# Cross-attention in split fp32: key maxima spread over the partitions by TensorE transposes

## The chip, the cores and the metric

One core of a Trainium2 chip runs the kernel. The time is the device time of one execution in microseconds (us). TensorE multiplies matrices, VectorE (DVE), ScalarE (ACT) and GpSimd (POOL) do the elementwise work, SyncE (SP) issues the transfers. A weight load of TensorE is shown as its own row, PEld.

## The reference

Eight batches of 512 rows attend over 512 context rows, width 1024, 16 heads of 64.

```python
a = _layer_norm(audio_kv, ln_gamma, ln_beta)
Q, K, V = hidden_states @ Wq.T, a @ Wk.T, a @ Wv.T      # each split into 16 heads
scores = einsum('bhtd,bhsd->bhts', Q, K) * HEAD_DIM ** -0.5
scores = where(mask, scores, -inf)
attn = softmax(scores, axis=-1)
out = einsum('bhts,bhsd->bhtd', attn, V) @ Wo.T
return hidden_states + tanh(gate) * out
```

## The kernel before

**Layout.** The scores lie transposed: the 512 keys in four blocks `s` of 128 partitions, the 512 queries along the free dimension, four PSUM banks `sc`. So the softmax's maximum over the keys is a maximum over partitions. Every fp32 operand of a matmul is split in a high and a low part (`_hi`, `_lo`), and three products (two for scores and values) stand for one.

**Bodies and halves.** `run_bodies` runs 64 bodies `k` (8 batches of 8 head pairs). A body has two halves `h`, one for each head of the pair. On TensorE a half is written in `body`: `scores` (8 matmuls), `values` of the half before (two parts of 4 matmuls, into the bank `pv[0]` or `pv[1]`), `turn_v` in the first half (4 transposes), and two `out_step` (6 matmuls each, of the body two before, into the banks `sc` that the subtraction has freed). Between them stand "fills": the 72 projection matmuls of the next body, handed out by `take(stream, n)` with the counts of the table `FILL`, 36 to a half. The last two bodies of a batch are of kind "prepare" (16 transposes of the context in each half) and "switch" (the first body with the new batch's operands next); the last body of all has no fills.

**The maximum.** `block_maxima` (L717) reduces each 32 x 32 block of the scores, so `mq` holds for every partition the maximum over one block. `group_maxima` (L723) reduces the four key blocks: `m_four[:, 0]` is 128 partitions x 16, where partition 32g + i and column c stand for query 32c + i and the keys of partition group g. ScalarE's `gather_maxima` (L527) copies groups 1 to 3 onto partitions 0 to 31, `key_maxima` (L730) reduces the four there and writes the result to each group (four instructions), and `spread_maxima` (L735) broadcasts and transposes it in 32 x 32 blocks to `m_b`, which `subtract` (L740) takes from the scores, two banks at a time. ScalarE then takes the exponential and the high part, GpSimd the low part `p_lo`.

**Order and waits.** Every engine runs its own list in order; semaphores join them. `out_step(k, h, p)` waits for `sub_done`, the subtraction of the banks that it overwrites; `values(.., i)` for `pl_done`; the scores for `acc_done` and, at a change of batch, `at_done`. On VectorE `q_low(k, 1)` stands between `group_maxima(k, 1)` and `key_maxima(k, 1)`.

Of the kernel before, what the change touches and what calls it, by code (L numbers as in the profile page):

```python
# [11 lines left out]
ALU = mybir.AluOpType  # L12

P = 128
B, T, D = 8, 512, 1024
HD = 64
KT = D // P
# [26 lines left out]
FILL = ((5, 4, 7, 2, 18), (5, 4, 9, 2, 16))  # L44
# [3 lines left out]
def xattn_kernel(nc, xT, ctx, mask, wts, gamma, beta, gate, yT, kept_hi, kept_lo, sums):  # L48
    es = ExitStack()
    with es:  # L50
# [6 lines left out]
        def sem(name):  # L57
# [15 lines left out]

        mq, m_four, m_all = sb("mq", [P, TB, 16]), sb("m_four", [P, 4, 16]), sb("m_all", [P, 16])
# [29 lines left out]
        mq_done, mo_done, mf_done, ma_done, mb_done, sub_done = (  # L104
            sem("mq_done"), sem("mo_done"), sem("mf_done"), sem("ma_done"), sem("mb_done"), sem("sub_done"))
# [15 lines left out]
        s_done = sem("s_done")  # L121
# [17 lines left out]
        groups = [slice(32 * g, 32 * (g + 1)) for g in range(4)]  # L139
# [203 lines left out]
        def _(pe):  # L343
# [14 lines left out]

            def turn_v(k):
                pe.wait_ge(vt_done, k + 1)  # L360
                for s in range(TB):
                    mm = pe.transpose(pj[0][:, 0, s * P:(s + 1) * P], vt[:, s * P:(s + 1) * P], ident[:])  # L362
                mm.then_inc(vtr_done, 1)

            def values(k, h, i):
                if i == 0:
                    ge(pe, oadd_done, k * 2 + h - 1)
                    if h == 0:
                        pe.wait_ge(vl_done, k + 1)
                pe.wait_ge(pl_done, k * 4 + 2 * h + i + 1)  # L370
                for s in (2 * i, 2 * i + 1):
                    w = v_st[:, s, 2 * h:2 * h + 2].rearrange("p a d -> p (a d)")
                    pe.matmul(pv[h][:, 0], w, p_hi[:, s], start=s == 0, stop=False)  # L373
                    mm = pe.matmul(pv[h][:, 0], w, p_lo[:, s], start=False, stop=s == TB - 1)  # L374
                mm.then_inc(pv_done, 1)
# [79 lines left out]
            def body(k, b, j, kind):  # L455
                stream = iter(()) if kind == "last" else projections(k, b, kind)
                for h in range(2):
# [5 lines left out]
                    if isinstance(k, int) and k == 0 and h == 0:  # L463
                        pe.wait_ge(mrow_done, 2)
                        pe.wait_ge(init_done, 5)
# [6 lines left out]
                    if started:  # L472
                        values(*before, 0)
                    take(stream, f[1])
                    if started:
                        values(*before, 1)
                    if h == 0:
                        turn_v(k)
                    take(stream, f[2])
# [4 lines left out]
                    take(stream, f[3] if kind != "prepare" else f[3] + 4)  # L484
# [4 lines left out]
                    take(stream, f[4] if kind != "prepare" else f[4] - 4)  # L489
# [24 lines left out]
        def _(act):  # L514
# [8 lines left out]

            def gather_maxima(k, h):
                act.wait_ge(mo_done, k * 2 + h + 1)
                for c in range(1, 4):
                    act.copy(m_four[groups[0], c], m_four[groups[c], 0]).then_inc(mf_done, 1)  # L527
# [84 lines left out]
            def body(k, b, j, kind):  # L612
# [3 lines left out]
                if not (isinstance(k, int) and k < 2):  # L616
                    o_high(k - 2)
                if kind == "prepare":
                    x_high(k, b, 0, (b + 1) % 2)
# [3 lines left out]
                gather_maxima(k, 0)  # L623
                split_w(b, WV, j + 1)
                if kind == "prepare":
                    for i in range(1, KT // 2):
                        x_high(k, b, i, (b + 1) % 2)
# [13 lines left out]
                if not last:  # L641
                    q_high(k, 0)
                    q_high(k, 1)
                if j == NORM_BODY and b < B - 1:
                    moments(b)
                gather_maxima(k, 1)
                if not last:
                    split_w(b, WQ, j + 2)
# [50 lines left out]
            act.wait_ge(init_done, 5)  # L699
# [14 lines left out]
        def _(dve):  # L714
# [5 lines left out]

            def group_maxima(k, h):
                dve.wait_ge(mq_done, k * 4 + 2 * h + 2)
                dve.tensor_reduce(out=m_four[:, 0], in_=mq[:].rearrange("p s b -> p b s"), op=ALU.max,  # L723
                                  axis=mybir.AxisListType.X).then_inc(mo_done, 1)

            def key_maxima(k, h):
                dve.wait_ge(mo_done, k * 2 + h + 1)
                dve.wait_ge(mf_done, k * 6 + 3 * h + 3)
                for g in range(4):
                    dve.tensor_reduce(out=m_all[groups[g]], in_=m_four[groups[0]].rearrange("p c b -> p b c"), op=ALU.max,  # L730
                                      axis=mybir.AxisListType.X).then_inc(ma_done, 1)

            def spread_maxima(k, h):
                dve.wait_ge(ma_done, k * 8 + 4 * h + 4)
                dve.transpose(m_b[:].rearrange("p (b i) -> p b i", i=32),  # L735
                              m_all[:].rearrange("p (b o) -> p b o", o=1).to_broadcast((P, 16, 32))).then_inc(mb_done, 1)
# [94 lines left out]
            def body(k, b, j, kind):  # L831
# [4 lines left out]
                block_maxima(k, 0, 1)  # L836
                group_maxima(k, 0)
                key_maxima(k, 0)
# [23 lines left out]
                group_maxima(k, 1)  # L862
                if not last:
                    q_low(k, 1)
                key_maxima(k, 1)
# [23 lines left out]

            dve.memset(masked[:], MASKED).then_inc(init_done, 1)  # L890
# [175 lines left out]
```

## Time and profile before

| | us |
|---|---|
| median of three runs (2049.52 to 2052.67) | 2050.16 |
| the profiled execution, its own time | 2052.67 |
| its span, first to last instruction | 2050.5 |
| TensorE busy | 1974.3 |
| VectorE, GpSimd, ScalarE busy | 1712.0, 1514.8, 1207.4 |

Matmuls are pipelined: a row's length overlaps the next, so the cost of one in a stream is the distance between starts. A row's start may lie ahead of the true one where its weight load waited; the next weight load's start then shows it. A wait is written behind the row that ended it, with the releaser's name.

### The profile page before, as it was taken

The page shows a single profiled execution, that of the slowest core. Times are in us where ns is not written, and L with a number is a line of the kernel's source. Part 1 is how long each engine was busy: PE and PEld are TensorE (multiplying, and loading weights), DVE is VectorE, ACT ScalarE, POOL GpSimd, SP SyncE. Part 2 cuts the span into 40 slices and gives each one's busy share as a digit, 9 for nine tenths or more (in the row PEclk, how much of TensorE's full clock was granted, in tenths as well). Part 3 has the DMA queues.
Part 4 walks back from the last instruction along what each step waited for, and adds up shares of the span by engine and source line. Part 5 has one row for each costly group of instructions (what it writes and reads, how often), then busy time and mean ns, then how long its engine had stood idle before and what let it go on. Part 6 is the DMA issues. An engine that isn't in the chain of part 4 may idle for free.

```text
span 2050.5 us, 26170 instructions
## 1 busy us (share of the span) xinstructions
PE 1974.3 (96%) x8704; PEld 1586.6 (77%) x8704; DVE 1712.0 (83%) x2460; ACT 1207.4 (59%) x1978; POOL 1514.8 (74%) x837
## 2 busy tenths in 40 slices
PE   6899989999999999999999999999999999999995
PEld 4688768888788877888778887888778888788874
DVE  7689768898789978889788897899878898888885
ACT  4766755557555575555755567555575557655552
POOL 6899986669856787767876678666885768865764
PEclk9999999999999999999999999999999999999998
DMA  6567544544355443554345443364443553354331
GB/s 244 195 236 247 188 155 161 212 176 155 124 197 182 154 155 129 205 186 167 118 153 196 178 166 125 133 241 161 148 148 126 214 191 136 124 181 152 134 116 63
DMA packets 137221, 342.00 MB, mean 167 GB/s; under 512 B 56576, under 2 KB 57600, under 8 KB 136192
## 3 DMA queue, kind: packets, MB, share of 16 engines
q1 hardware_dynamic: 137088, 340.33, 47.3%
q8 instruction: 70, 1.15, 0.2%
q14 instruction: 63, 0.52, 0.1%
HBM read 288.89 MB, written 51.38 MB: 166 GB/s over the span
## 4 chain that ended last, share of the span: by engine, by line
PE 82%; POOL 9%; DVE 3%; ACT 2%; issue 1%; DMA 1%; SPq 0%; POOLq 0%; ACTq 0%; DVEq 0%
PE pj L429 15%; PE pj L433 15%; PE pj L431 15%; PE sc L381 6%; PE sc L385 5%; PE sc L382 5%; PE pv L373 5%; PE pv L374 5%; PE sc L355 5%; PE sc L356 5%; POOL a_lo L972 4%; POOL p_lo L938 2%; PE pj L362 1%; PE sc L448 1%; POOL prob L942 1%
## 5 line engine op out<-in xcount | busy, mean ns | idle before, releaser
L938 POOL TENSOR_TENSOR p_lo<-prob,p_hi 128x1024 fp32r<-128x1024 f32 x256 | 613.7, 2407 | 199.3 <-ACT p_hi L547 199.1
L429 PE MATMUL pj<-a_hi,w_hi 128*128 128x512 f32 x1024 | 402.3, 393 | 5.1 <-DVE v_st L762 2.2
L433 PE MATMUL pj<-a_hi,w_lo 128*128 128x512 f32 x1024 | 400.6, 391 | 0.0
L431 PE MATMUL pj<-a_lo,w_hi 128*128 128x512 f32 x1024 | 400.2, 391 | 0.0
L717 DVE TRANSPOSE_TENSOR_REDUCE mq<-sc 128x32 f32<-128x1024 f32 x256 | 304.7, 1228 | 99.6 <-PE sc L356 98.9
L785 DVE SCALAR_TENSOR_TENSOR xy<-sc,tg_b,xy 128x1024 f32<-128x1024 f32 x256 | 321.3, 1273 | 51.5 <-PE sc L385 45.4
L542 ACT ACTIVATE prob<-prob 128x1024 f32<-128x1024 f32 x256 | 271.6, 1061 | 138.6 <-DVE prob L740 138.3
L942 POOL TENSOR_TENSOR prob<-prob 128x1024 f32<-128x1024 f32 x128 | 307.0, 2399 | 0.0
L740 DVE TENSOR_TENSOR prob<-sc,m_b 128x1024 f32<-128x1024 f32 x256 | 301.5, 1219 | 4.5
L949 POOL TENSOR_TENSOR r_b<-o,r_b 128x512 f32<-128x512 f32 x64 | 83.9, 1312 | 262.3 <-DVE r_b L757 261.8
L547 ACT CAST p_hi<-prob 128x1024 fp32r<-128x1024 f32 x256 | 269.5, 1053 | 3.4
L381 PE MATMUL sc<-o_hi,w_hi 128*128 128x512 f32 x512 | 217.2, 424 | 19.0 <-DVE prob L740 10.9
L429 PEld LDWEIGHTS pj<-a_hi,w_hi 128*128 128x128 f32 x1024 | 192.7, 188 | 50.0 <-POOL a_lo L972 4.4
L431 PEld LDWEIGHTS pj<-a_lo,w_hi 128*128 128x128 f32 x1024 | 192.6, 188 | 41.2
L433 PEld LDWEIGHTS pj<-a_hi,w_lo 128*128 128x128 f32 x1024 | 192.5, 188 | 41.2
L373 PE MATMUL pv<-p_hi,v_st 128*128 128x512 f32 x512 | 201.3, 393 | 16.9 <-POOL p_lo L938 16.9
L429 PE MATMUL pj<-x_hi,w_hi 128*128 128x512 f32 x512 | 208.4, 407 | 6.1 <-issue 2.9
L553 ACT CAST qt<-pj 64x512 fp32r<-64x512 f32 x128 | 74.4, 581 | 232.5 <-PE sc L356 208.7
L355 PE MATMUL sc<-qt,kt 128*128 128x512 f32 x512 | 201.2, 393 | 6.7 <-DVE kt L773 4.2
L385 PE MATMUL sc<-o_lo,w_hi 128*128 128x512 f32 x512 | 204.4, 399 | 0.1
L382 PE MATMUL sc<-o_hi,w_lo 128*128 128x512 f32 x512 | 203.4, 397 | 0.0
L431 PE MATMUL pj<-x_lo,w_hi 128*128 128x512 f32 x512 | 202.2, 395 | 0.0
(82 smaller groups left out, 3696.3 us busy)
## 6 DMA issues: line engine op xcount, KB each, us to landing
w_hi<-kept_hi SPq DMA_DIRECT2D x225, 512.0 KB, 3.7
w_lo<-kept_lo SPq DMA_DIRECT2D x225, 512.0 KB, 4.6
cx<-in_ctx SPq DMA_DIRECT2D x32, 512.0 KB, 6.7
xy<-in_xT SPq DMA_DIRECT2D x32, 512.0 KB, 6.7
kept_hi<-w_hi SPq DMA_DIRECT2D x32, 512.0 KB, 5.5
kept_lo<-w_lo SPq DMA_DIRECT2D x32, 512.0 KB, 6.2
out_y<-xy SPq DMA_DIRECT2D x7, 2048.0 KB, 9.8
w_raw<-in_wq SPq DMA_DIRECT2D x8, 512.0 KB, 4.9
```

The source lines that it names most:

```text
L355: pe.matmul(sc[:, s], kt[:, h, 0, cols], qt[:, h, 0], start=True, stop=False)
L373: pe.matmul(pv[h][:, 0], w, p_hi[:, s], start=s == 0, stop=False)
L381: pe.matmul(dst, w_hi[:, slot, cols], o_hi[:], start=True, stop=False)
L382: pe.matmul(dst, w_lo[:, slot, cols], o_hi[:], start=False, stop=False)
L385: mm = pe.matmul(dst, w_hi[:, slot, cols], o_lo[:], start=False, stop=True)
L429: pe.matmul(dst[:, 0], w_hi[:, w, cols], s_hi[:, i], start=i == 0, stop=False)
L431: pe.matmul(dst[:, 0], w_hi[:, w, cols], s_lo[:, i], start=False, stop=False)
L433: mm = pe.matmul(dst[:, 0], w_lo[:, w, cols], s_hi[:, i], start=False, stop=i == KT - 1)
L717: dve.tensor_reduce(out=mq[:, 2 * i:2 * i + 2], in_=sc[:, 2 * i:2 * i + 2].rearrange("p s (b j) -> p s b j", j=32), op=ALU.max, axis=mybir ...
L785: dve.scalar_tensor_tensor(out=y, in0=sc[:, 2 * where:2 * where + 2], scalar=tg_b[:, bass.ds(parity, 1)], in1=y, op0=ALU.mult, op1=ALU.add ...
L938: pool.tensor_tensor(p_lo[:, 2 * i:2 * i + 2], prob[:, h, 2 * i:2 * i + 2], f32(p_hi[:, 2 * i:2 * i + 2]), ALU.subtract).then_inc(pl_done, 1)
L942: pool.tensor_tensor(prob[:, h, 0:2], prob[:, h, 0:2], prob[:, h, 2:4], ALU.add).then_inc(sum_done, 1)
```

## The change

The three copies of ScalarE go. `key_maxima` is now the reduction of the four key blocks (into `m_cols`, whose other columns are zero). TensorE transposes `m_cols` into the free first columns of `pv[h]` (`maxima_turned`): 16 partitions (the query blocks) now hold 4 x 32 values in a row. `group_maxima` reduces the four groups there in two instructions, the second of which writes its result four times (`m_rows`, 16 x 128). TensorE transposes that back (`maxima_back`) behind the first, and `spread_maxima` reads it from PSUM. `FILL` has one entry more, for the fills between the two transposes and behind them. The wait for `oadd_done` moves from `values` to the first transpose, two start-up memsets are added, `split_w` comes ahead of all four `x_high` in a "prepare" body, and `moments` between the two `q_high`.

```diff
@@ -41,7 +41,7 @@
 MASK_BODY, NORM_BODY = 2, 5
 
 
-FILL = ((5, 4, 7, 2, 18), (5, 4, 9, 2, 16))
+FILL = ((5, 5, 2, 2, 2, 20), (5, 5, 2, 2, 2, 20))
 assert all(sum(f) == 3 * KT * 3 // 2 for f in FILL)
 
 
@@ -70,8 +70,8 @@
         prob = sb("prob", [P, 2, TB, T])
         p_hi, p_lo = sb("p_hi", [P, TB, T], F32R), sb("p_lo", [P, TB, T], F32R)
         m_b, r_b = sb("m_b", [P, T]), sb("r_b", [P, T])
-
-        mq, m_four, m_all = sb("mq", [P, TB, 16]), sb("m_four", [P, 4, 16]), sb("m_all", [P, 16])
+        mq, m_cols, m_rows = sb("mq", [P, TB, 16]), sb("m_cols", [P, P]), sb("m_rows", [P, 4, 32])
+        m_two = sb("m_two", [P, 64])
         rq, r_four = sb("rq", [P, 2, 16]), sb("r_four", [P, 4, 16])
         r_sum, r_inv = sb("r_sum", [P, 16]), sb("r_inv", [P, 16])
         o_tmp, o32 = sb("o_tmp", [P, T]), sb("o32", [P, T])
@@ -356,6 +355,15 @@
                         mm = pe.matmul(sc[:, s], kt[:, h, 1, cols], qt[:, h, 1], start=False, stop=True)
                     mm.then_inc(s_done, 1)
 
+            def maxima_turned(k, h):
+                pe.wait_ge(mc_done, k * 2 + h + 1)
+                ge(pe, oadd_done, k * 2 + h - 1)
+                pe.transpose(pv[h][:, 0, 0:P], m_cols[:], ident[:]).then_inc(mf_done, 1)
+
+            def maxima_back(k, h):
+                pe.wait_ge(mr_done, k * 2 + h + 1)
+                pe.transpose(pv[h][:, 0, P:2 * P], m_rows[:].rearrange("p c i -> p (c i)"), ident[:]).then_inc(mt_done, 1)
+
             def turn_v(k):
                 pe.wait_ge(vt_done, k + 1)
                 for s in range(TB):
@@ -363,10 +371,8 @@
                 mm.then_inc(vtr_done, 1)
 
             def values(k, h, i):
-                if i == 0:
-                    ge(pe, oadd_done, k * 2 + h - 1)
-                    if h == 0:
-                        pe.wait_ge(vl_done, k + 1)
+                if i == 0 and h == 0:
+                    pe.wait_ge(vl_done, k + 1)
                 pe.wait_ge(pl_done, k * 4 + 2 * h + i + 1)
                 for s in (2 * i, 2 * i + 1):
                     w = v_st[:, s, 2 * h:2 * h + 2].rearrange("p a d -> p (a d)")
@@ -471,22 +477,25 @@
                     started = h or not (isinstance(k, int) and k == 0)
                     if started:
                         values(*before, 0)
+                    maxima_turned(k, h)
                     take(stream, f[1])
+                    maxima_back(k, h)
+                    take(stream, f[2])
                     if started:
                         values(*before, 1)
                     if h == 0:
                         turn_v(k)
-                    take(stream, f[2])
+                    take(stream, f[3])
                     out_step(k, h, 0, kind)
                     if kind == "prepare":
                         turn_ctx(k, b, 4 * h)
                         turn_ctx(k, b, 4 * h + 1)
-                    take(stream, f[3] if kind != "prepare" else f[3] + 4)
+                    take(stream, f[4] if kind != "prepare" else f[4] + 4)
                     out_step(k, h, 1, kind)
                     if kind == "prepare":
                         turn_ctx(k, b, 4 * h + 2)
                         turn_ctx(k, b, 4 * h + 3)
-                    take(stream, f[4] if kind != "prepare" else f[4] - 4)
+                    take(stream, f[5] if kind != "prepare" else f[5] - 4)
 
             def drain():
                 k = LAST + 1
@@ -521,11 +530,6 @@
                 ge(act, w_out[slot], 32 * PAIRS if slot != kind else 32 * pair)
                 act.copy(w_hi[:, slot], w_raw[:, m % 2]).then_inc(whi_done, 1)
 
-            def gather_maxima(k, h):
-                act.wait_ge(mo_done, k * 2 + h + 1)
-                for c in range(1, 4):
-                    act.copy(m_four[groups[0], c], m_four[groups[c], 0]).then_inc(mf_done, 1)
-
             def copy_vt(k):
                 act.wait_ge(v_done, k + 1)
                 ge(act, vtr_done, k)
@@ -615,16 +619,13 @@
                 copy_vt(k)
                 if not (isinstance(k, int) and k < 2):
                     o_high(k - 2)
+                split_w(b, WV, j + 1)
                 if kind == "prepare":
-                    x_high(k, b, 0, (b + 1) % 2)
+                    for i in range(KT // 2):
+                        x_high(k, b, i, (b + 1) % 2)
                 if kind == "switch":
                     for i in range(KT // 2, KT):
                         a_high(k, b, i)
-                gather_maxima(k, 0)
-                split_w(b, WV, j + 1)
-                if kind == "prepare":
-                    for i in range(1, KT // 2):
-                        x_high(k, b, i, (b + 1) % 2)
                 if begun:
                     o_move(k - 1, 1)
                 exp(k, 0, 0)
@@ -640,11 +641,9 @@
                     a_float(b, 3)
                 if not last:
                     q_high(k, 0)
+                    if j == NORM_BODY and b < B - 1:
+                        moments(b)
                     q_high(k, 1)
-                if j == NORM_BODY and b < B - 1:
-                    moments(b)
-                gather_maxima(k, 1)
-                if not last:
                     split_w(b, WQ, j + 2)
                 if kind == "prepare":
                     split_w(b, WO, PAIRS - 1, WQ)
@@ -718,22 +717,24 @@
                     "p s (b j) -> p s b j", j=32), op=ALU.max, axis=mybir.AxisListType.X,
                     apply_transpose=True).then_inc(mq_done, 1)
 
+            def key_maxima(k, h):
+                dve.wait_ge(mq_done, k * 4 + 2 * h + 2)
+                dve.tensor_reduce(out=m_cols[:, 0:16], in_=mq[:].rearrange("p s b -> p b s"), op=ALU.max,
+                                  axis=mybir.AxisListType.X).then_inc(mc_done, 1)
+
             def group_maxima(k, h):
-                dve.wait_ge(mq_done, k * 4 + 2 * h + 2)
-                dve.tensor_reduce(out=m_four[:, 0], in_=mq[:].rearrange("p s b -> p b s"), op=ALU.max,
-                                  axis=mybir.AxisListType.X).then_inc(mo_done, 1)
-
-            def key_maxima(k, h):
-                dve.wait_ge(mo_done, k * 2 + h + 1)
-                dve.wait_ge(mf_done, k * 6 + 3 * h + 3)
-                for g in range(4):
-                    dve.tensor_reduce(out=m_all[groups[g]], in_=m_four[groups[0]].rearrange("p c b -> p b c"), op=ALU.max,
-                                      axis=mybir.AxisListType.X).then_inc(ma_done, 1)
+                dve.wait_ge(mf_done, k * 2 + h + 1)
+                dve.tensor_reduce(out=m_two[0:16], in_=pv[h][0:16, 0, 0:P].rearrange("p (a i) -> p i a", a=2),
+                                  op=ALU.max, axis=mybir.AxisListType.X).then_inc(mg_done, 1)
+                dve.wait_ge(mg_done, k * 2 + h + 1)
+                dve.tensor_reduce(out=m_rows[0:16], in_=m_two[0:16].rearrange("p (o a i) -> p o i a", o=1, a=2).to_broadcast(
+                    (16, 4, 32, 2)), op=ALU.max, axis=mybir.AxisListType.X).then_inc(mr_done, 1)
 
             def spread_maxima(k, h):
-                dve.wait_ge(ma_done, k * 8 + 4 * h + 4)
+                dve.wait_ge(mt_done, k * 2 + h + 1)
                 dve.transpose(m_b[:].rearrange("p (b i) -> p b i", i=32),
-                              m_all[:].rearrange("p (b o) -> p b o", o=1).to_broadcast((P, 16, 32))).then_inc(mb_done, 1)
+                              pv[h][:, 0, P:P + 16].rearrange("p (b o) -> p b o", o=1).to_broadcast((P, 16, 32))
+                              ).then_inc(mb_done, 1)
 
             def subtract(k, h, i):
                 dve.wait_ge(mb_done, k * 2 + h + 1)
@@ -834,8 +835,8 @@
                 stats = {} if b == B - 1 else ROW_STATS
                 block_maxima(k, 0, 0)
                 block_maxima(k, 0, 1)
+                key_maxima(k, 0)
                 group_maxima(k, 0)
-                key_maxima(k, 0)
                 spread_maxima(k, 0)
                 subtract(k, 0, 0)
                 subtract(k, 0, 1)
@@ -859,10 +860,10 @@
                     q_low(k, 0)
                 block_maxima(k, 1, 0)
                 block_maxima(k, 1, 1)
-                group_maxima(k, 1)
+                key_maxima(k, 1)
                 if not last:
                     q_low(k, 1)
-                key_maxima(k, 1)
+                group_maxima(k, 1)
                 spread_maxima(k, 1)
                 subtract(k, 1, 0)
                 subtract(k, 1, 1)
@@ -887,6 +888,8 @@
                 for n in range(TB):
                     accumulate(k, 2, n, n, n % 2, (B - 1) % 2)
 
+            dve.memset(m_cols[:], 0.0).then_inc(init_done, 1)
+            dve.memset(m_rows[:], 0.0).then_inc(init_done, 1)
             dve.memset(masked[:], MASKED).then_inc(init_done, 1)
             dve.memset(eps[:], EPS).then_inc(eps_done, 1)
             dve.memset(m_b[:], 0.0).then_inc(row_done, 1)
```

TensorE, second half of the body k = 3: from the middle of `values(3, 0, 0)` (pv<-p_hi) to the start of `values(3, 0, 1)`. Before:

```order
L373 MATMUL pv<-p_hi,v_st 128x512
L374 MATMUL pv<-p_lo,v_st 128x512
L433 MATMUL pj<-a_hi,w_lo 128x512
L429 MATMUL pj<-a_hi,w_hi 128x512
L431 MATMUL pj<-a_lo,w_hi 128x512
L433 MATMUL pj<-a_hi,w_lo 128x512
L373 MATMUL pv<-p_hi,v_st 128x512
```

Now:

```order
L379 MATMUL pv<-p_hi,v_st 128x512
L380 MATMUL pv<-p_lo,v_st 128x512
L361 MATMUL pv<-ident,m_cols 128x128
L439 MATMUL pj<-a_hi,w_lo 128x512
L435 MATMUL pj<-a_hi,w_hi 128x512
L437 MATMUL pj<-a_lo,w_hi 128x512
L439 MATMUL pj<-a_hi,w_lo 128x512
L435 MATMUL pj<-a_hi,w_hi 128x512
L365 MATMUL pv<-ident,m_rows 128x128
L437 MATMUL pj<-a_lo,w_hi 128x512
L439 MATMUL pj<-a_hi,w_lo 128x512
L379 MATMUL pv<-p_hi,v_st 128x512
```

Two transposes stand in the row, with five fills between them, and three fills more are ahead of the second part of `values`.

TensorE, the same half: from the end of `values(3, 0, 1)` to the first matmul of `out_step` (sc<-o_hi,w_hi). Before:

```order
L374 MATMUL pv<-p_lo,v_st 128x512
L429 MATMUL pj<-a_hi,w_hi 128x512
L431 MATMUL pj<-a_lo,w_hi 128x512
L433 MATMUL pj<-a_hi,w_lo 128x512
L429 MATMUL pj<-a_hi,w_hi 128x512
L431 MATMUL pj<-a_lo,w_hi 128x512
L433 MATMUL pj<-a_hi,w_lo 128x512
L429 MATMUL pj<-a_hi,w_hi 128x512
L431 MATMUL pj<-a_lo,w_hi 128x512
L433 MATMUL pj<-a_hi,w_lo 128x512
L381 MATMUL sc<-o_hi,w_hi 128x512
```

Now:

```order
L379 MATMUL pv<-p_hi,v_st 128x512
L380 MATMUL pv<-p_lo,v_st 128x512
L435 MATMUL pj<-a_hi,w_hi 128x512
L437 MATMUL pj<-a_lo,w_hi 128x512
L387 MATMUL sc<-o_hi,w_hi 128x512
```

Seven of the nine fills have gone from here. From the scores to `out_step` there are 14 fills where there were 18; in a first half 14 where there were 16.

VectorE, second half of the body k = 2 (qt<-pj,qt is `q_low`). Before:

```order
L717 TENSOR_REDUCE mq<-sc 128x32 x2
L723 TENSOR_REDUCE m_four<-mq 128x16
L768 TENSOR_TENSOR qt<-pj,qt 64x512
L730 TENSOR_REDUCE m_all<-m_four 32x16 x4
L735 STREAM_TRANSPOSE m_b<-m_all 128x512
L740 TENSOR_TENSOR prob<-sc,m_b 128x1024 x2
```

Now:

```order
L716 TENSOR_REDUCE mq<-sc 128x32 x2
L722 TENSOR_REDUCE m_cols<-mq 128x16
L769 TENSOR_TENSOR qt<-pj,qt 64x512
L727 TENSOR_REDUCE m_two<-pv 16x64
L730 TENSOR_REDUCE m_rows<-m_two 16x128
L735 STREAM_TRANSPOSE m_b<-pv 128x512
L741 TENSOR_TENSOR prob<-sc,m_b 128x1024 x2
```

`q_low` stands at the same place, now between the reduction that feeds the first transpose and the one that reads it; in the first half nothing stands there.

## Rows read from the trace of the kernel before

**Rows 1.** The page's first part: busy us, share of the span and instructions of each engine.
```profile
PE 1974.3 (96%) x8704; PEld 1586.6 (77%) x8704; DVE 1712.0 (83%) x2460; ACT 1207.4 (59%) x1978; POOL 1514.8 (74%) x837
```

**Rows 2.** Stretches of the span: length, each engine's busy time, granted clock, DMA share, GB/s.
```profile
215.00:290.00 75.00, 66.68 (x287) 51.34 (x285) 50.42 (x72) 50.36 (x83) 74.49 (x46) 0.95 0.46 162
290.00:1995.00 1705.00, 1687.52 (x7502) 1362.23 (x7500) 1454.64 (x2086) 1006.61 (x1667) 1232.01 (x681) 1.00 0.46 163
```

**Rows 3.** TensorE's timeline, two halves: start us, us, engine, line, operation, out<-in, shapes, count.
```profile
1040.46 0.39 PE L429 MATMUL pj<-x_hi,w_hi 128*128 128x512 f32 x1
...
1055.69 0.39 PE L429 MATMUL pj<-a_hi,w_hi 128*128 128x512 f32 x1
...
1061.36 0.39 PE L433 MATMUL pj<-a_hi,w_lo 128*128 128x512 f32 x1
...
1070.47 0.39 PE L429 MATMUL pj<-x_hi,w_hi 128*128 128x512 f32 x1
```

**Rows 4.** Weight loads around both halves' first output step; in brackets the idle time and its releaser.
```profile
1046.51 0.19 PEld L382 LDWEIGHTS sc<-o_hi,w_lo 128*128 128x128 f32 x1
...
1061.63 0.19 PEld L381 LDWEIGHTS sc<-o_hi,w_hi 128*128 128x128 f32 x1 [0.31 <-DVE prob L740]
1061.74 0.19 PEld L382 LDWEIGHTS sc<-o_hi,w_lo 128*128 128x128 f32 x1
```

**Rows 5.** VectorE's timeline in the second half that begins at 1055.69.
```profile
1057.40 0.26 DVE L723 TENSOR_REDUCE m_four<-mq 128x16 f32<-128x64 f32 x1
1057.69 0.69 DVE L768 TENSOR_TENSOR qt<-pj,qt 64x512 fp32r<-64x512 f32 x1
...
1059.61 0.71 DVE L735 STREAM_TRANSPOSE m_b<-m_all 128x512 f32<-128x512 f32 x1
1060.36 2.35 DVE L740 TENSOR_TENSOR prob<-sc,m_b 128x1024 f32<-128x1024 f32 x2
```

**Rows 6.** Who waited for whom, whole span: us in total, times, longest us.
```profile
PEld sc L381 <- DVE prob L740: 47.6, 115, 4.4
```

**Rows 7.** TensorE's timeline around the four transposes of V in the first half.
```profile
1044.09 0.39 PE L374 MATMUL pv<-p_lo,v_st 128*128 128x512 f32 x1
1044.32 0.60 PE L362 MATMUL pj<-ident,vt 128*128 128x128 f32 x4
...
1044.99 0.40 PE L431 MATMUL pj<-x_lo,w_hi 128*128 128x512 f32 x1
```

**Rows 8.** Groups by form, whole span: count | busy us, mean ns of one | idle before, releaser.
```profile
L717 DVE TRANSPOSE_TENSOR_REDUCE mq<-sc 128x32 f32<-128x1024 f32 x256 | 304.7, 1228 | 99.6 <-PE sc L356 98.9
...
L730 DVE TENSOR_REDUCE m_all<-m_four 32x16 f32<-32x64 f32 x512 | 131.4, 257 | 77.9 <-ACT m_four L527 61.7
...
L746 DVE TRANSPOSE_TENSOR_REDUCE rq<-prob 128x16 f32<-128x512 f32 x128 | 89.9, 703 | 8.5 <-POOL prob L944 6.6
...
L527 ACT COPY m_four<-m_four 32x16 f32<-32x16 f32 x384 | 77.9, 203 | 172.9 <-DVE m_four L723 166.4
...
L362 PE MATMUL pj<-ident,vt 128*128 128x128 f32 x256 | 38.2, 271 | 0.0
...
L723 DVE TENSOR_REDUCE m_four<-mq 128x16 f32<-128x64 f32 x128 | 34.1, 266 | 4.4
...
L829 DVE BATCH_NORM_AGGREGATE mv<-bn 128x2 f32<-128x12 f32 x32 | 3.4, 168 | 0.8
```

**Rows 9.** Timeline at one change of batch, rows of three engines.
```profile
1008.36 0.19 PEld L429 LDWEIGHTS pj<-x_hi,w_hi 128*128 128x128 f32 x1 [0.89 <-issue]
...
1011.66 1.11 DVE L730 TENSOR_REDUCE m_all<-m_four 32x16 f32<-32x64 f32 x4 [1.96 <-ACT m_four L527]
...
1028.65 0.50 PE L373 MATMUL pv<-p_hi,v_st 128*128 128x512 f32 x1 [1.42 <-POOL p_lo L938]
```

**Rows 10.** TensorE's waits from 45 to 105 us and from 215 to 290 us.
```profile
PE sc L355 <- DVE kt L773: 4.2, 2, 2.1
...
PE pv L373 <- POOL p_lo L938: 5.7, 3, 2.6
```

More of the change, by code:

```diff
@@ L103, in xattn_kernel @@
         init_done, row_done, mask_done, mrow_done = sem("init_done"), sem("row_done"), sem("mask_done"), sem("mrow_done")
-        mq_done, mo_done, mf_done, ma_done, mb_done, sub_done = (
-            sem("mq_done"), sem("mo_done"), sem("mf_done"), sem("ma_done"), sem("mb_done"), sem("sub_done"))
+        mq_done, mc_done, mg_done, mr_done, mb_done, sub_done = (
+            sem("mq_done"), sem("mc_done"), sem("mg_done"), sem("mr_done"), sem("mb_done"), sem("sub_done"))
         rq_done, rsum_done, rinv_done, rb_done = sem("rq_done"), sem("rsum_done"), sem("rinv_done"), sem("rb_done")
@@ L119, in xattn_kernel @@
         rstd_done, z_done, xlp_done, alp_done = sem("rstd_done"), sem("z_done"), sem("xlp_done"), sem("alp_done")
-        s_done = sem("s_done")
+        s_done, mf_done, mt_done = sem("s_done"), sem("mf_done"), sem("mt_done")
         vtr_done, pv_done, op_done = sem("vtr_done"), sem("pv_done"), sem("op_done")
@@ L138, in xattn_kernel @@
         halves = (slice(0, HD), slice(HD, P))
-        groups = [slice(32 * g, 32 * (g + 1)) for g in range(4)]
         def splits(b, kind, pair):
@@ L464, in body @@
                         pe.wait_ge(mrow_done, 2)
-                        pe.wait_ge(init_done, 5)
+                        pe.wait_ge(init_done, 7)
                     if j == 0 and h == 0 and not (isinstance(k, int) and k == 0):
@@ L698, in _ @@
             act.copy(w_hi[:, WV], w_raw[:, 0]).then_inc(whi_done, 1)
-            act.wait_ge(init_done, 5)
+            act.wait_ge(init_done, 7)
             mask_rows(-1, -1)
```

## The prediction

> **What bounds the kernel now.** I read the busy times first, then the stretches, then the waits, and last the timeline of one ordinary pair of half-bodies. TensorE is busy for 1974.3 of 2050.5 us [rows 1]. The stretches show where it is not [rows 2]: from 290 to 1995 us, some 56 of the 64 bodies, it idles 1705.0 - 1687.5 = 17.5 us in all, at a granted clock of 1.00. From 215 to 290 us it idles 75.0 - 66.7 = 8.3 us. The rest lies in the first two hundred microseconds and in the drain. So hardly anything is left to win on this engine, and whatever is put on it, or makes it wait once per half, counts 128 times.
>
> An ordinary body is two halves. I measure each from its first fill (the first projection matmul behind the scores). The first half starts at 1040.46 and the second at 1055.69, the next body at 1070.47 [rows 3]: 15.23 and 14.78 us. Both hold 64 matmuls of 512 columns; the first has the four transposes of V besides. From 1055.69 to 1061.36 there are 25 steps of one matmul, so one costs 0.227 us (the 391 ns of a record overlap the next); the 38 matmuls from 1061.74 to 1070.47 step by 0.230 us.
>
> The one wait in such a half stands ahead of `out_step(.., 0, ..)`: its weight load stands idle 0.31 us and starts at 1061.63, and the load after it starts at 1061.74, when the first matmul really begins [rows 4]. VectorE's first subtraction releases it [rows 5]: the two take 2.35 us from 1060.36, each about 1.22 long with 0.09 of overlap between them, so the first ends at 1061.58 and the load follows 0.05 later. 115 such waits sum to 47.6 us of the load row [rows 6]; the matmul itself is late by only about 0.11 us, since its load is no longer hidden. Fills and maxima are in balance there: without the wait the matmul would come at 1061.36 + 0.23 = 1061.59.
>
> **TensorE: two transposes more per half.** 256 are added. A single one between two long matmuls does not occur before; chains of four do. From 1044.09 to 1044.99 lie two long steps (0.45) and four transposes: 0.45 / 4 = 0.11 us each [rows 7]. I take 0.11 also for one alone, since in the chain each already pays for one exposed load; the ends are 0.06 (128 columns at the step of 512) and 0.27 (its recorded length, rows 8). That is 0.22 us per half, 28 us in all, were nothing else changed. The Trainium skill (TensorE: Matmul & The Clock Gate, "Part 4: PE-mode transpose") gives about 275 ns for a 128x128 transpose inside a kernel; the 271 ns of the record agree as a latency. As occupancy, 256 of them would be an estimated 70 us instead of 28; the step of 0.11 us speaks against that reading.
>
> **VectorE and ScalarE: the way to the maximum.** Before, in the second half: `m_four` ends at 1.97 us (1057.66), ScalarE's three copies run beside `q_low`, then four `m_all`, `m_b` from 3.92 and the subtraction from 4.67 [rows 5]. Now the copies (77.9 us of ScalarE, which is idle 41% of the time) and the four reductions (131.4 us of VectorE) go [rows 8]. In their place stands a chain that goes to TensorE and back twice. Its unseen links are two reductions on 16 partitions, of 128 elements out of PSUM and of 256 with a repeated operand. Nearest rows: 0.17 us for 12 elements, 0.266 for 64, 0.703 for 512, 1.228 for 1024 out of PSUM [rows 8]. These lie on a line of about 1 ns per element above 0.20 us, so I take 0.36 and 0.46, with 0.03 of the first for PSUM. Ends: 0.17 and 0.70 for each. By the Trainium skill (VectorE: DVE Perf Modes, "The TRN2 errata") they would be (120 + 128) and (58 + 256) cycles at 0.96 GHz, an estimated 0.26 and 0.33 us, 0.23 less for the pair, which would bring the total near 2104 us. The same rule makes 0.13 us of the 64-element reduction, whose row has 0.266, so the trace does not agree at this size.
>
> The links between engines come from rows: 0.06 us from a VectorE end to TensorE's load, 0.11 until the matmul when that load was not hidden, 0.04 between dependent VectorE instructions, and 0.31 from a transpose's start to the VectorE instruction that reads it (0.27 of record and 0.04).
>
> **Second half, new.** `q_low(k,1)` now stands between `key_maxima` and `group_maxima`: it ends at 2.69, long after the first transpose, so `m_two` starts at 2.73. 2.73 + 0.36 + 0.04 + 0.46 = 3.59; the load of the second transpose at 3.65, the transpose at 3.76; `m_b` from 4.07 to 4.81 (0.71, and 0.03 for PSUM); the first subtraction from 4.85 to 6.07; the output step's load at 6.13, its matmul at 6.24. Before it was at 6.05. TensorE itself would be there at 3.76 + 0.11 + 6 x 0.227 + 2 x 0.227 = 5.68, so it stands still for 0.56 us, and 0.37 us ahead of the second transpose (own pace 2.14 + 0.11 + 5 x 0.227 = 3.39).
> The larger part comes behind: the table puts 14 fills ahead of that step where 18 stood, so 42 matmuls follow it, not 38. 6.24 + 42 x 0.2297 = 15.89, against 14.78: **+1.11 us**.
>
> **First half, new.** No `q_low` stands in the chain. `m_cols` ends at 1.98, where `m_four` does in either half, the load goes at 2.04, the transpose at 2.14, `m_two` starts at 2.45, `m_rows` ends at 3.31; second transpose 3.48, `m_b` 3.79 to 4.53, subtraction 4.57 to 5.79, the output step's matmul at 5.96, 0.09 us earlier than its 6.05 of before (1046.51 less 1040.46, rows 3 and 4). TensorE's own pace, 3.48 + 0.11 + 6 x 0.227 + 0.45 + 2 x 0.227 = 5.86, is nearly that. Ahead stand 14 fills, not 16: 42 matmuls behind it and not 40, 2 x 0.23 = 0.46. Together **+0.37 us**.
>
> **The sum.** An ordinary body costs 1.48 us more; bodies 2 to 62, less the last two of each of the first seven batches, make 47: 69.6 us. The first halves of the seven "prepare" bodies: 7 x 0.37 = 2.6.
> The three halves around each change of batch go by another engine. There TensorE waits for `vt` (listed as issue), then for the first subtraction, which comes late since VectorE waited 1.96 us for ScalarE's copies, and 1.42 us for GpSimd's `p_lo`, which stands behind eight `a_lo` [rows 9]. GpSimd's chain runs from the subtraction of the "prepare" second half (0.19 later now) to `values(.., 1)` of the "switch" second half; behind that come 48 matmuls, not 51 (-0.69). I take -0.5 us per change of batch, -3.5. If TensorE were the bound there too, it would be up to +2.6 each, +18; that is the other end.
> Bodies 0 and 1: +1 (waits of up to 2.1 us for `kt` absorb some of it, rows 10). In batch 0, whose last bodies wait 5.7 us for `p_lo` [rows 10], -1. The freed copies and memsets: 0, since neither engine is waited for there, and the last body has nothing to hide the chain behind, but it is as long as before within 0.1.
> 69.6 + 2.6 - 3.5 + 1 - 1 = +68.7 us, on the profiled execution's 2052.67: 2121.4. That execution is 2.5 us above the median of the three, so I predict 2119 us.
>
> **Rivals.**
> 1. Cheap maxima. The two reductions at their lower end (0.17 each) shorten the chain by 0.48 us: both output steps at 5.87 (the second transpose can't come before 3.39), a body +1.0, the total 2097. For it: 16 partitions of 128. Against: `m_all` ran on 32 partitions and took 257 ns, `m_four` on 128 took 266 [rows 8], so fewer partitions save nothing. To fall to the bare transposes (second half +0.11, body +0.22, 2060) the chain would have to be 1.04 us shorter than 6.24; the two reductions are only 0.82 of it.
> 2. Dear maxima. With 0.70 each the chain grows by 0.58, a body costs 2.6, and the total is 2178; with repeated reads that cost twice (0.26 more) it is 2145. Also for it: the first transpose is queued on TensorE behind `values(.., 0)`, so where `p_lo` is late the maxima are late too, which VectorE's old chain was not.
> 3. The other side: not slower. The gather copies stand behind ScalarE's four `a_high` at each change of batch and no longer do. If this relief took away all of TensorE's idle time from 215 to 1995 us, 25.8 us, while the transposes stayed hidden as in the bare case (+10), the time would be 2035. It decides once an ordinary body costs under 0.5 us more; against it stand the four fills moved behind the output step, which alone are 0.92.
>
> **How the numbers follow.** The forecast, 2104 to 2136 us by the pair of reductions at 0.6 to 1.0 us: 0.68. The cheap side, 2056 to 2104: 0.16. The dear side, over 2136, with the changes of batch at their upper end among it: 0.12. Not slower: 0.04. The range goes into both neighbours, 2090 to 2141. A difference of 0.2% (4 us) is about what the measurement can tell from none: faster 0.03, within it 0.02, slower 0.95.
>
> **What would show it.** In the profile after: matmul groups `pv<-ident,m_cols` and `pv<-ident,m_rows`, 128 each; `m_two` near 0.36 and `m_rows` near 0.46 us; ordinary halves of 15.6 and 15.9 us; a wait of the output step's load for the subtraction above 0.6 us in second halves; a wait of the `m_rows` transpose for VectorE in second halves only; ScalarE's busy time down by some 78 us and VectorE's by about 22 (131.4 less 128 x 0.82 and 128 x 0.03 for the spreads out of PSUM). It is wrong if the second halves stay near 15.0 (the chain hidden), if the `m_cols` transpose waits in ordinary bodies for longer than 0.1 us, or if the waits for `p_lo` at the change of batch are gone while the time there still grows.

## The result, and the profile after

The changed kernel takes 2085.03 us (median of 4 runs, 2083.68 to 2085.34) against 2050.80 before (4 runs): a ratio of 1.0165, 95% interval 1.0147 to 1.0182. It is slower by 34 us. I had forecast 2119 us, slower by 68.5, with a range of 2090 to 2141: the sign held, the size was double what came, and the time lies below the range.

The page's first part, and its chain, of the kernel after [rows 1 for before]:

```profile
span 2082.2 us, 25979 instructions
PE 2015.6 (97%) x8960; PEld 1586.7 (76%) x8960; DVE 1672.4 (80%) x2206; ACT 1129.5 (54%) x1594; POOL 1513.7 (73%) x837
...
PE 75%; POOL 10%; DVE 7%; ACT 5%; issue 2%; DMA 1%; SPq 0%; POOLq 0%; ACTq 0%
```

VectorE lost 39.6 us of work, ScalarE 77.9 (its copies, to the tenth), TensorE gained 41.3 us of busy time, and the span grew by 31.7. Two engines were relieved and the third, which sets the time, got more.

VectorE's timeline, one ordinary body after. Its first half begins at 1053.67 (first fill), its second at 1069.02 and the next body at 1084.61, by the rows of TensorE further down:

```profile
1055.37 0.27 DVE L722 TENSOR_REDUCE m_cols<-mq 128x16 f32<-128x64 f32 x1
1056.06 0.28 DVE L727 TENSOR_REDUCE m_two<-pv 16x64 f32<-16x128 f32 x1 [0.42 <-PE pv L361]
1056.37 0.42 DVE L730 TENSOR_REDUCE m_rows<-m_two 16x128 f32<-16x256 f32 x1
1057.34 0.72 DVE L735 STREAM_TRANSPOSE m_b<-pv 128x512 f32<-128x512 f32 x1 [0.55 <-PE pv L365]
1058.09 2.35 DVE L741 TENSOR_TENSOR prob<-sc,m_b 128x1024 f32<-128x1024 f32 x2
...
1070.73 0.26 DVE L722 TENSOR_REDUCE m_cols<-mq 128x16 f32<-128x64 f32 x1
1071.02 0.69 DVE L769 TENSOR_TENSOR qt<-pj,qt 64x512 fp32r<-64x512 f32 x1
1071.75 0.28 DVE L727 TENSOR_REDUCE m_two<-pv 16x64 f32<-16x128 f32 x1
1072.06 0.42 DVE L730 TENSOR_REDUCE m_rows<-m_two 16x128 f32<-16x256 f32 x1
1072.90 0.72 DVE L735 STREAM_TRANSPOSE m_b<-pv 128x512 f32<-128x512 f32 x1 [0.42 <-PE pv L365]
1073.65 2.35 DVE L741 TENSOR_TENSOR prob<-sc,m_b 128x1024 f32<-128x1024 f32 x2
```

The subtraction starts at 4.42 us of the first half and 4.63 of the second, where it was at 4.67 before [rows 5]. So the way over TensorE is no longer than the way over ScalarE. And still the kernel is slower. TensorE's rows of the same body show where (L387 is the first matmul of the output step; L361 and L365 are the two transposes):

```profile
1053.67 0.40 PE L435 MATMUL pj<-x_hi,w_hi 128*128 128x512 f32 x1
...
1069.02 0.39 PE L435 MATMUL pj<-a_hi,w_hi 128*128 128x512 f32 x1
...
1074.33 0.39 PE L437 MATMUL pj<-a_lo,w_hi 128*128 128x512 f32 x1
1074.93 0.50 PE L387 MATMUL sc<-o_hi,w_hi 128*128 128x512 f32 x1 [0.21 <-DVE prob L741]
...
1084.61 0.39 PE L435 MATMUL pj<-x_hi,w_hi 128*128 128x512 f32 x1
```

and its weight loads (below: the load row), where a wait is seen in full. The matmul behind is late by less, since a part of the load would have been hidden [rows 4 for before]:

```profile
1055.69 0.14 PEld L361 LDWEIGHTS pv<-ident,m_cols 128*128 128x128 f32 x1 [0.23 <-DVE m_cols L722]
...
1056.84 0.14 PEld L365 LDWEIGHTS pv<-ident,m_rows 128*128 128x128 f32 x1
...
1059.37 0.19 PEld L387 LDWEIGHTS sc<-o_hi,w_hi 128*128 128x128 f32 x1 [0.21 <-DVE prob L741]
1059.47 0.19 PEld L388 LDWEIGHTS sc<-o_hi,w_lo 128*128 128x128 f32 x1
...
1071.04 0.14 PEld L361 LDWEIGHTS pv<-ident,m_cols 128*128 128x128 f32 x1 [0.25 <-DVE m_cols L722]
...
1072.53 0.14 PEld L365 LDWEIGHTS pv<-ident,m_rows 128*128 128x128 f32 x1 [0.43 <-DVE m_rows L730]
...
1074.93 0.19 PEld L387 LDWEIGHTS sc<-o_hi,w_hi 128*128 128x128 f32 x1 [0.65 <-DVE prob L741]
1075.04 0.19 PEld L388 LDWEIGHTS sc<-o_hi,w_lo 128*128 128x128 f32 x1
```

In the second half the output step's matmul really starts at 1075.04, 6.02 us, as early as before (6.05), but TensorE has done four fills fewer by then and has four more to come. From there to 1084.61 lie 42 matmuls in 9.57 us. In the first half it starts at 5.80.

The spans taken apart at the start of the last scores matmul, the one ahead of each half's first fill (us, the two profiled executions). Body 8, the first behind batch 0, stands by itself, since it holds a part of the wait at that change of batch:

| part | before | after | difference |
|---|---|---|---|
| up to the last of the first scores | 45.1 | 46.2 | +1.1 |
| bodies 0 and 1 | 55.7 | 53.4 | -2.2 |
| last two bodies of batch 0 | 77.6 | 74.1 | -3.5 |
| body 8 | 31.9 | 30.9 | -1.0 |
| 46 ordinary first halves | 700.7 | 705.9 | +5.1 (0.11 each) |
| 46 ordinary second halves | 679.5 | 716.7 | +37.2 (0.81 each) |
| six later changes of batch, 4 halves each | 401.6 | 398.8 | -2.9 |
| last body and what follows | 58.6 | 56.3 | -2.3 |

Nearly all of the loss is in one place: the second half of every ordinary body.

### The profile page after: what moved, and what is told of

It is laid out like the page before. It is cut to its first block, busy times and chain, and to the rows that moved or that the text cites. A ratio compares the mean times of both kernels' runs of the same rounds, so it can differ in the third digit from the quotient of the medians.

```text
span 2082.2 us, 25979 instructions
## 1 busy us (share of the span) xinstructions
PE 2015.6 (97%) x8960; PEld 1586.7 (76%) x8960; DVE 1672.4 (80%) x2206; ACT 1129.5 (54%) x1594; POOL 1513.7 (73%) x837
## 4 chain that ended last, share of the span: by engine, by line
PE 75%; POOL 10%; DVE 7%; ACT 5%; issue 2%; DMA 1%; SPq 0%; POOLq 0%; ACTq 0%
PE pj L435 13%; PE pj L439 13%; PE pj L437 13%; PE sc L387 5%; PE sc L354 5%; PE sc L355 5%; PE sc L391 5%; PE sc L388 5%; PE pv L379 4%; PE pv L380 4%; POOL a_lo L975 4%; DVE prob L741 3%; POOL p_lo L941 2%; DVE m_b L735 2%; PE pv L365 1%
## 5 line engine op out<-in xcount | busy, mean ns | idle before, releaser
L439 PE MATMUL pj<-a_hi,w_lo 128*128 128x512 f32 x1024 | 406.4, 397 | 0.0
L437 PE MATMUL pj<-a_lo,w_hi 128*128 128x512 f32 x1024 | 404.9, 395 | 0.0
L786 DVE SCALAR_TENSOR_TENSOR xy<-sc,tg_b,xy 128x1024 f32<-128x1024 f32 x256 | 320.9, 1272 | 37.2 <-PE sc L391 31.9
L570 ACT COPY o_tmp<-pv 64x512 f32<-64x512 f32 x128 | 74.2, 580 | 504.8 <-PE pv L380 504.8
L387 PE MATMUL sc<-o_hi,w_hi 128*128 128x512 f32 x512 | 212.0, 414 | 18.8 <-DVE prob L741 12.0
L439 PE MATMUL pj<-x_hi,w_lo 128*128 128x512 f32 x512 | 207.4, 405 | 0.0
L437 PE MATMUL pj<-x_lo,w_hi 128*128 128x512 f32 x512 | 206.4, 403 | 0.0
```

Of the source, the lines that this page charges most:

```text
L387: pe.matmul(dst, w_hi[:, slot, cols], o_hi[:], start=True, stop=False)
L437: pe.matmul(dst[:, 0], w_hi[:, w, cols], s_lo[:, i], start=False, stop=False)
L439: mm = pe.matmul(dst[:, 0], w_lo[:, w, cols], s_hi[:, i], start=False, stop=i == KT - 1)
L786: dve.scalar_tensor_tensor(out=y, in0=sc[:, 2 * where:2 * where + 2], scalar=tg_b[:, bass.ds(parity, 1)], in1=y, op0=ALU.mult, op1=ALU.add ...
```

## Experiments

**The table in the second half.** Theory A: the maximum's new way is fine, the table puts too few fills ahead of the wait. Theory B: VectorE's way delays whatever follows it.

```diff
-FILL = ((5, 5, 2, 2, 2, 20), (5, 5, 2, 2, 2, 20))
+FILL = ((5, 5, 2, 2, 2, 20), (5, 5, 2, 4, 2, 18))
```

> The changed kernel with two fills of the second half moved from behind the output steps to ahead of the first one: FILL second row (5, 5, 2, 4, 2, 18), 16 fills ahead of the wait for the subtraction and not 14. Theory A (the loss is the table: the way to the maximum ends at 6.02 us of an ordinary second half and TensorE stands there with nothing to do from 5.54 on): two fills cost 0.45 us and fit into that wait, a second half falls from 15.59 to about 15.14 us, the kernel by 46 to 48 times 0.45, from 2085 to about 2064 us. Theory B (VectorE's longer way to the maximum delays everything behind it, whatever TensorE does meanwhile): no change, 2085.

Measured 2064.16 us, ratio to the kernel before 1.0055 (1.0040 to 1.0070). An ordinary second half fell from 15.58 to 15.12 us (716.7 and 695.4 us over 46).

```diff
+FILL = ((5, 5, 2, 2, 2, 20), (5, 5, 2, 6, 2, 16))
```

> The changed kernel with FILL second row (5, 5, 2, 6, 2, 16): 18 fills ahead of the wait, as many as the kernel before had. Theory A: TensorE's own pace reaches the output step at 6.45 us, behind the subtraction (6.02), the wait is gone and a second half takes 6.45 + 38 x 0.228 = 15.1 us; the same 2063 to 2065 us as with 16, a plateau. Theory B: 2085.

Measured 2060.95 us, ratio 1.0034 (1.0020 to 1.0049). The waits of this run, us in total, times, longest:

```profile
PEld pv L361 <- DVE m_cols L722: 33.3, 120, 1.4
PEld pv L365 <- DVE m_rows L730: 28.5, 64, 1.0
PEld sc L387 <- DVE prob L741: 14.7, 62, 1.6
```

against 33.9, 28.3 and 48.8 us in the changed kernel, whose third row is

```profile
PEld sc L387 <- DVE prob L741: 48.8, 117, 1.3
```

Theory A is borne out and B is not: moving two and four fills ahead takes 21 and 24 us off the median, and 1.1 and 1.3% off the ratio. The plateau between 16 and 18 is there within 3 us, and 2.4 of them lie in the ordinary second halves (695.4 and 693.0 us), where the load is still a little late with 16.

**The same table in the kernel before.** If the table alone is the loss, it must cost the old maximum as much.

```diff
-FILL = ((5, 4, 7, 2, 18), (5, 4, 9, 2, 16))
+FILL = ((5, 4, 5, 2, 20), (5, 4, 5, 2, 20))
```

> The kernel before, its maximum untouched (ScalarE's copies, no transposes), with only the counts changed to the new ones ahead of the output step: FILL (5, 4, 5, 2, 20) in both rows, 14 fills and not 16 and 18. Theory A: the matmul behind the subtraction stays at 6.05 us and 2 and 4 fills more stand behind it: halves of 15.69 and 15.70 us, a body +1.38, the kernel 2051 + 47 x 1.38 + 3 = about 2119 us. Theory B (the counts cost little, the transposes and VectorE's way do it): within 10 us of 2051.

Measured 2117.39 us, ratio 1.0315 (1.0299 to 1.0330). Its load row at the output step of a second half, which begins at 1090.19, shows a wait of 1.22 us where [rows 4] have 0.31; in first halves it is 0.76. The load after it, where the matmul really begins, is at 6.05 us as before:

```profile
1096.13 0.19 PEld L381 LDWEIGHTS sc<-o_hi,w_hi 128*128 128x128 f32 x1 [1.22 <-DVE prob L740]
1096.24 0.19 PEld L382 LDWEIGHTS sc<-o_hi,w_lo 128*128 128x128 f32 x1
```

Its ordinary halves take 15.67 and 15.67 us, forecast 15.69 and 15.70. So with equal counts ahead of the wait, the new way to the maximum is the better one by 32 us (2117 and 2085): the change holds a gain and a larger loss.

**The bare transposes.** The identity is transposed twice per half in the kernel before; nobody reads the result.

```diff
+            def two_more(k, h, where):
+                if where == 0:
+                    ge(pe, oadd_done, k * 2 + h - 1)
+                pe.transpose(pv[h][:, 0, where * P:(where + 1) * P], ident[:], ident[:])
...
                         values(*before, 0)
+                    two_more(k, h, 0)
                     take(stream, f[1])
+                    two_more(k, h, 1)
```

> The kernel before with two transposes of the identity added per half on TensorE (into the free bank pv[h], nobody reads them, they wait for nothing), behind the first part of values and ahead of the second: the bare price of the 256 transposes. Theory A: 0.11 us each; but 0.11 per half is taken back, since the output step then comes on its own pace at 6.12 us where it waited until 6.05; 128 x 0.07 to 0.11 us, about 2060 to 2065. Full price, nothing taken back: 2079. Occupancy by their recorded 0.27 us: 2105 or more.

Measured 2066.52 us, ratio 1.0065 (1.0049 to 1.0081), 13 us for 256. TensorE's timeline of this run:

```profile
1050.88 0.39 PE L379 MATMUL pv<-p_lo,v_st 128*128 128x512 f32 x1
1051.11 0.27 PE L362 MATMUL pv<-ident 128*128 128x128 f32 x1
1051.13 0.47 PE L438 MATMUL pj<-x_hi,w_lo 128*128 128x512 f32 x1
1051.45 0.39 PE L434 MATMUL pj<-x_hi,w_hi 128*128 128x512 f32 x1
1051.68 0.40 PE L436 MATMUL pj<-x_lo,w_hi 128*128 128x512 f32 x1
```

From 1050.88 to 1051.45 lie two long matmuls (0.454) and a transpose: 0.12 us for one alone, whose record says 0.27. Occupancy by the record's length would be 0.27 each and 70 us in all, against 13 measured, and is ruled out as a price in a stream. The 275 ns that the Trainium skill gives for such a transpose inside a kernel (TensorE: Matmul & The Clock Gate, "Part 4: PE-mode transpose") is near the record's length and is not that price.

An ordinary half grew by 0.13 us. That is the difference of two things. In a second half the last fill ahead of the output step starts 0.29 us later than before (medians, 5.953 against 5.667 us), which is 0.14 for each transpose: the 0.12 us, and the matmuls behind it, which step at up to 236 ns for a while. And the wait ahead of the output step, 0.16 us of it visible (the matmul at 6.05, TensorE's own pace 5.67 + 0.23), went away: TensorE's own work stood in its place.

**`q_low` out of the chain.** The trace shows the second transpose's load idle for 0.43 us in each second half, behind `q_low`. Is that a loss?

```diff
                 key_maxima(k, 1)
+                group_maxima(k, 1)
                 if not last:
                     q_low(k, 1)
-                group_maxima(k, 1)
```

> The changed kernel with q_low(k, 1) moved behind group_maxima(k, 1) on VectorE, table unchanged. The second transpose of a second half waited for m_rows (load idle 0.43 us) because q_low stood ahead of it. Theory A (the wait that counts is the one for the subtraction): the transpose no longer waits, but the way to the maximum gets only some 0.1 to 0.2 us shorter, since q_low now lies in VectorE's wait for the second transpose and ends 0.1 us behind it; 47 x 0.1 to 0.2, about 2076 to 2080 us. Theory C (each wait on TensorE costs what it shows, 0.43 less the part that a load hides, 0.24, and the same again at the output step): 2062 or less.

Measured 2084.86 us, ratio 1.0156 (1.0140 to 1.0171): nothing, against 1.0165 of the changed kernel, and less than the 5 to 9 us I had given it. VectorE in this run, in a second half that begins at 1068.01 (its `m_cols` at 1.71 as in the others):

```profile
1069.72 0.27 DVE L722 TENSOR_REDUCE m_cols<-mq 128x16 f32<-128x64 f32 x1
1070.41 0.28 DVE L727 TENSOR_REDUCE m_two<-pv 16x64 f32<-16x128 f32 x1 [0.42 <-PE pv L361]
1070.72 0.42 DVE L730 TENSOR_REDUCE m_rows<-m_two 16x128 f32<-16x256 f32 x1
1071.17 0.69 DVE L769 TENSOR_TENSOR qt<-pj,qt 64x512 fp32r<-64x512 f32 x1
1071.90 0.72 DVE L735 STREAM_TRANSPOSE m_b<-pv 128x512 f32<-128x512 f32 x1
```

and two rows of who waited for whom in the same run:

```profile
PEld sc L387 <- DVE prob L741: 61.8, 117, 1.6
...
PEld pv L365 <- DVE m_rows L730: 2.0, 2, 1.0
```

The spread begins at 3.89 us, where it was at 3.88: `q_low` has only gone from one side of the transpose to the other, on the same engine. The waits show the transpose's gone (28.3 to 2.0) and the one for the subtraction longer by 13 us; TensorE arrives earlier and leaves at the same time. Theory C, that each wait shown is worth its time, falls.

The same edit where no later wait is left, with the table of 18:

> As before, with FILL second row (5, 5, 2, 6, 2, 16), so that no wait for the subtraction is left in a second half. Now the time of a second half is TensorE's own pace, and the wait at the second transpose (0.24 us beyond the hidden load) is taken off it in full: theory A says 53 x 0.24, from 2061 to about 2048 us. If the transpose's wait is not on TensorE's path either, no change from 2061.

Measured 2051.91 us, ratio 0.9996 (0.9987 to 1.0006), against 1.0034 with the table alone: now it is worth 8 to 9 us (ratios and medians), 0.21 per ordinary second half (693.0 to 683.2 us over 46), somewhat less than the 13 forecast. This version is level with the kernel before.

**A sixth fill ahead of the first transpose.**

```diff
+FILL = ((6, 5, 1, 4, 2, 18), (6, 5, 1, 6, 2, 16))
```

> As the last, with a sixth fill ahead of the first transpose, so that its load no longer waits for m_cols (0.25 us idle, 0.05 to 0.08 of it visible), and 18 and 20 fills... in all 16 and 18 ahead of the output step: FILL (6, 5, 1, 4, 2, 18), (6, 5, 1, 6, 2, 16). Theory A: ordinary halves at TensorE's own pace, 14.56 + 0.24 and 15.01 + 0.24 us, nothing idle but the changes of batch, which the new way already shortened by some 8 us: about 2042 to 2046 us, below the kernel before (2050 to 2053). If single transposes cost more by themselves (0.16 each as they show in the changed kernel, wait or not): 2055.

The counts ahead of the output step are 16 and 18; "18 and 20" in that text is a slip. So in a first half the edit does two things: the sixth fill, and two fills from behind the output step to ahead of it (14 became 16). In a second half it does the first alone (18 stay). Measured 2047.61 us (8 runs), ratio 0.9976 (0.9966 to 0.9986): faster than the kernel before by 0.24%, and the fastest version here; a little less fast than forecast. Its waits, the same rows as above:

```profile
PEld sc L387 <- DVE prob L741: 11.5, 52, 1.6
PEld pv L361 <- DVE m_cols L722: 4.4, 5, 1.4
...
PEld pv L365 <- DVE m_rows L730: 2.0, 2, 1.0
```

Its ordinary halves take 15.27 and 14.85 us, where TensorE's own work would be 15.25 and 14.80 by my sum; before they were 15.23 and 14.77. It is the rest of the program, -9.5 us in the same table of parts, that makes it faster.

Against the run before, all of the gain within ordinary bodies lies in first halves (706.0 to 702.3 us over 46), and which of the two edits brought it is not separated. The second halves took 683.2 and 683.0: the sixth fill took the waits for `m_cols` off the load row (33.6 to 4.4 us in both kinds of half together) and gained nothing there, since the first transpose and with it the subtraction came 0.18 us later and the output step's load waited again (0.18 us, where it had been on time). It is the lesson of `q_low` once more.

**ScalarE's order.** With the order of `split_w`, `x_high` and `moments` of the kernel before:

> As the last, with ScalarE's order as in the kernel before (one x_high ahead of split_w, moments behind both q_high): that part of the change undone. Expected: no difference from e7, within 2 us, since ScalarE is waited for by nobody at those places; if some of the 8 us at the start and in batch 0 come from this order, up to 5 us more.

Measured 2049.49 us, ratio 0.9978 (0.9968 to 0.9987), not to be told from the last. In the profiled executions bodies 0 and 1 took 55.0 us, against 53.8 with the new order; the last two bodies of batch 0 took 74.5 and 74.6. So the new order may hold some 1.2 us of the nearly 2 that bodies 0 and 1 gained over the kernel before (55.7), by one profile of each, and nothing of the gain in the last two bodies of batch 0.

## Why the prediction was wrong

**What held.** TensorE bounds the kernel, and what stands on it per half decides. The transposes' 0.11 us: 0.12 for a single one, 0.14 with the slower matmuls behind it. Each added wait stood where it was put: the second transpose waits for `m_rows` in second halves only (64 of 128), the output step waits 0.65 us of load time, forecast above 0.6. The first transpose's load is late by a quarter of a microsecond, of which 0.05 is visible in the matmul; by the load row this is more than the 0.1 us named as a sign of being wrong, by the matmul it is not. The fills behind the step were named as the larger part, and the two runs on the table and the one on the kernel before came within 3 us of what that mechanism says.

**The step that failed: the body's +1.48 us, which measured 0.92.** Forty-seven bodies by 1.48 were 69.6 us; the same 47 gave 41.4: 42.3 in the 46 of the table, 0.92 each, and -1.0 in body 8. The waits stood where they were put; three terms were too large:

- *The way to the maximum, second half.* The output step was put at 6.24 and came at 6.02. The two reductions, "2.73 + 0.36 + 0.04 + 0.46 = 3.59", took 0.28 and 0.42, not 0.36 and 0.46, and ended at 3.46: 0.13 of the 0.22. The link over TensorE, from the second transpose's load to VectorE's next instruction, was 0.11 + 0.31 = 0.42 in the sum and is 0.37 (1072.53 to 1072.90): 0.05. The rest is hundredths in the spread and the load's release.
- *First half.* I had the second transpose's load wait for `m_rows` until 3.37. It goes at 3.17 (1056.84) without an idle entry, near TensorE's own pace, because the maxima came 0.2 us earlier by the same terms. The output step stands at 5.80, not 5.96.
- *What follows the output step.* Both halves took 42 steps of 0.2297 us from the kernel before, where the mean of 38 steps behind a late load was 0.2297. They took 9.57 and 9.55 us, not 9.65 and 9.64. That the four added steps lie at the end of the half, where one costs 0.227, is only 0.01 of it. The rest is the stretch of slower steps behind the output step: in the kernel before it is 23 matmuls long (mean 0.231), here nine in second halves and five in first ones (medians over 46 halves), and then 0.227 again. A mean from the kernel before doesn't carry over; why the stretch got shorter is open.

Together 0.30 us in a second half and 0.25 in a first, each in 47 bodies, and all of one sign: the values taken were on the dear side every time. The prediction also took the visible wait ahead of the output step as 0.11 us where its own figures, 1061.74 less 1061.59, give 0.15; the sum does not use it. The range covered an error of the reductions alone and not of three terms in one direction. The rival "cheap maxima" names the right side, not the cause: the reductions together took 0.70 us, near my 0.82 and far from its 0.34, and the time came out below its 2097 as well.

**A second miss, 9 us: what lies outside the ordinary bodies.** The forecast had -0.9 us there, and the parts in the table sum to -9.7 (all rows but the 46 bodies and body 8). With the 28 us of the bodies this makes the 37 between the +68.7 forecast and the +31.7 of the two profiles. The changes of batch gave -0.5 us each over four halves (-2.9 over six), where the forecast had -0.5 for three of them and +0.37 for the fourth, with GpSimd's wait still there but halved (8.2 us ahead of `values` on TensorE over the whole run, 16.9 before). VectorE's busy time fell by 39.6 us where I had 22: the reductions again, for the greater part. I gave batch 0 nothing but +1 and -1; bodies 0 and 1 and the last two of batch 0 gave back 5.7 us, and the last body and the drain 2.3. Why is open. That the freed ScalarE is the reason is not shown: from 215 to 290 us VectorE waited 2.7 us for its copies before, and 4.2 us for the two transposes after. The run with ScalarE's old order rules the reordering out for the last two bodies of batch 0, not for bodies 0 and 1.

**"Not slower".** At these counts the gain outside the ordinary bodies was too small to turn the sign, as said; with the table mended and `q_low` moved it does turn it, by 3 to 7 us (the interval of that ratio). That this gain is the rival's relief of ScalarE is not shown.

## What to carry to other kernels

When an engine is the bound and hands out filler work around a wait, the price of a change is the work moved behind that wait; count it before the latencies. A wait in the trace is worth its time only if no later wait on the same engine catches up with it: here the same 0.43 us cost nothing with a wait behind it and 8 to 9 us in all without. A new producer chain needs its own filler table: the same change was worth +34 us with one table, and -5 with another and one instruction moved.

## What the runs showed of the hardware

- A 128 x 128 fp32 transpose between two 512-column matmuls takes 0.12 us of the stream while its record says 0.27. Its result is in VectorE's hands 0.37 us after its load starts where that load was late (1055.69 to 1056.06, 1072.53 to 1072.90), and 0.50 us where it ran ahead behind a matmul (1056.84 to 1057.34).
- The stream has stretches of slower steps. In ordinary halves of the kernel before, the 23 matmuls behind the late load at the output step go at 224 to 236 ns, mean 231, and then at 227 again, which adds 0.1 us. A late load alone does not explain it. With the two bare transposes that load is on time (0.04 us idle, as between any two loads of the stream), and the 23 matmuls still step at 231:

```profile
1070.38 0.39 PE L438 MATMUL pj<-a_hi,w_lo 128*128 128x512 f32 x1
1070.60 0.40 PE L386 MATMUL sc<-o_hi,w_hi 128*128 128x512 f32 x1
...
1075.92 0.39 PE L438 MATMUL pj<-a_hi,w_lo 128*128 128x512 f32 x1
```

In the changed kernel the load is late by 0.65 us, and only nine matmuls are slow. In second halves with 18 fills, where it is on time, none is. Why is open.
- A small fp32 reduction is not cheap for having 16 partitions: 279 ns for 128 elements out of PSUM, 419 for 256 with a repeated operand, beside 265 for 64 elements on 128 partitions. By the formula of the Trainium skill (VectorE: DVE Perf Modes, "The TRN2 errata") the first two would be an estimated 258 and 327 ns; the trace is above both, by 21 and 92 ns.
